# First tile of a factorized interaction kernel: b0 carried in w0's load, sums and rounding of the first weights moved to VectorE

## What was changed

- b0 (two numbers for each partition) was a load of its own on ScalarE's queue. It now stands in front of the first part of w0, in one load of 2056 bytes for each partition; that part has a tile of its own.
- Chunk 4 and chunks 5 and 6 of w0: the sum of chunk 4 was GpSimd's and is now VectorE's, so that VectorE makes both.
- The rounding of w1's first quad was ScalarE's, between its two roundings of h0. It is now VectorE's, ahead of the quad's split and of the splits of h0.
- Chunk 4 of layer 0 is done for the first tile and then, after that tile's chunks 5 and 6, for the second.
- In the first product, the matmul with w1's rest comes ahead of the one with h0's rest.

```diff
--- before.py
+++ after.py
@@ -44,7 +44,7 @@
 W0PARTS = [(0, 2), (2, 4), (4, NCH)]
 W0_BY_SCALAR = 2
 W0SUMS = [(0, 2, 0), (2, 4, 1), (4, 5, 2), (5, NCH, 2)]
-W0_BY_VECTOR = [0, 3]
+W0_BY_VECTOR = [0, 2, 3]
 PICKED_IN = [0, 1, 2, 2, 3, 3, 4]
 PICK_HIGH = 2
 
@@ -138,11 +138,11 @@
 ]
 W1_POOL = [2, 3, 4, 5, 7, 9]
 
-W1_ROUND_VECTOR = [3, 5]
+W1_ROUND_VECTOR = [0, 3, 5]
 W1_ROUND_STEP = [-1, -1, -1, 2, 2, 5, 6, 9, 9, 10]
 W1_SPLIT_STEP = [-1, -1, -1, -1, -1, 4, 8, 7, 13, 9]
 
-L0_BOTH = 5
+L0_BOTH = 4
 
 LOADS = [
     ["w1", 1],
@@ -164,7 +164,7 @@
 V_EARLY, S_EARLY = (len([s for s in STEPS[:EARLY_G_STEP + 1] if s in at]) for at in (V_AT, S_AT))
 
 
-def build(nc, xsel, xz, xn, xrow_in, w0pq, w1, w2, b0rows, b1rows, b2rows, y1, y2):
+def build(nc, xsel, xz, xn, xrow_in, w0pq, w1, w2, b1rows, b2rows, y1, y2):
     f32 = mybir.dt.float32
     f32r = mybir.dt.float32r
     ALU = mybir.AluOpType
@@ -215,7 +215,8 @@
         y2l = [sb(f"y2l{n}", [2 * HB, S]) for n in range(2)]
         y2m = [sb(f"y2m{n}", [2 * HB, S]) for n in range(2)]
         y2s = [sb(f"y2s{n}", [HB, S]) for n in range(2)]
-        b0c = sb("b0c", [P, 2])
+        w0first = sb("w0first", [P, 2 + 2 * S * W0PARTS[0][1]])
+        b0c = w0first[:, 0:2]
         b2r = sb("b2r", [P, S])
         times_d = sb("times_d", [P, HB])
 
@@ -249,7 +250,6 @@
         s_pick = sem("operands_picked")
         s_xa = sem("first_operands_loaded")
         s_xlast = sem("last_pairs_operands_loaded")
-        s_first = sem("b0_and_rows_loaded")
         s_w0r = sem("w0_last_chunk_rounded")
         s_w0c = sem("w0_last_chunk_split")
         s_zr = sem("last_pairs_rounded")
@@ -302,6 +302,16 @@
         def pair_columns(j):
             return slice(columns(2 * j).start, columns(2 * j + 1).stop)
 
+        def w0_home(part):
+
+            return w0ab[:, w0cols[part]] if part else w0first[:, 2:]
+
+        def load_w0(engine, part):
+
+            cols = slice(w0cols[part].start + (2 if part else 0), w0cols[part].stop + 2)
+            to = w0ab[:, w0cols[part]] if part else w0first[:, :]
+            engine.dma_start(to, run(w0pq, cols)).then_inc(s_w0in[part], 16)
+
         def run(dram, cols):
 
             return dram[P * cols.start:P * cols.stop].rearrange("(p n) -> p n", p=P)
@@ -405,7 +415,7 @@
 
             lo, hi, part = W0SUMS[n]
             c = slice(lo - W0PARTS[part][0], hi - W0PARTS[part][0])
-            halves = w0ab[:, w0cols[part]].rearrange("p (h c s) -> p h c s", h=2, s=S)
+            halves = w0_home(part).rearrange("p (h c s) -> p h c s", h=2, s=S)
             wait(s_w0in[part], 16)
             return engine.tensor_tensor(w0s[:, lo:hi, :], halves[:, 0, c, :], halves[:, 1, c, :], ALU.add)
 
@@ -455,7 +465,7 @@
             sp.dma_start(fsel, xsel).then_inc(s_fsel, 16)
             sp.dma_start(x[0][:, XA, :], x_run(0, XA, XA + 1)[:, 0, :]).then_inc(s_xa, 16)
             for n in range(W0_BY_SCALAR, len(W0PARTS)):
-                sp.dma_start(w0ab[:, w0cols[n]], run(w0pq, w0cols[n])).then_inc(s_w0in[n], 16)
+                load_w0(sp, n)
             for n in range(2):
                 sp.dma_start(wf[:, columns(n)], run(w1, columns(n))).then_inc((s_wfirst, s_win[0])[n], 16)
             for what, n in LOADS:
@@ -491,9 +501,8 @@
         @block.scalar
         def _(act):
             for n in range(W0_BY_SCALAR):
-                act.dma_start(w0ab[:, w0cols[n]], run(w0pq, w0cols[n])).then_inc(s_w0in[n], 16)
+                load_w0(act, n)
             act.dma_start(x[0][0:LR, XC, :], x_run(0, XC, XC + 1)[0:LR, 0, :]).then_inc(s_xlast, 16)
-            act.dma_start(b0c[:, :], b0rows).then_inc(s_first, 16)
 
             act.wait_ge(s_zero, 1)
             nc.scalar.activation(zero[:, :], zero[:, :], ACT.Identity)
@@ -526,9 +535,8 @@
             act.wait_ge(s_mk, 1)
             nc.scalar.activation(fselr[0:F, SEL:SEL + GN], first_fields[0:F, :], ACT.Copy).then_inc(s_xh, 1)
             nc.scalar.activation(fselr[0:F, SELECT[1]], selb[0:F, SELECT[1]], ACT.Copy).then_inc(s_sel[1], 1)
-            act.wait_ge(s_first, 16)
+            act.wait_ge(s_w0in[0], 16)
             round_h0(0, 0)
-            round_w1(0)
             round_h0(0, 1)
             for k in range(1, NQ):
                 if W1_ROUND_STEP[k] < 0:
@@ -587,6 +595,11 @@
                                                in1=h0h[g % 2][:, c].bitcast(f32), op0=ALU.add,
                                                op1=ALU.subtract).then_inc(s_h0l, 1)
 
+            def round_w1(k):
+
+                dve.wait_ge(*w1_loaded(k))
+                nc.vector.tensor_copy(wh[:, columns(k)], wf[:, columns(k)]).then_inc(s_whv, 1)
+
             def split_w1(k):
                 if k not in W1_POOL:
 
@@ -645,18 +658,18 @@
                     dve.wait_ge(s_zl, 1)
                 pairs(nc.vector, dve.wait_ge, 0, c).then_inc(s_z, 1)
 
-            sum_w0(nc.vector, dve.wait_ge, W0_BY_VECTOR[1]).then_inc(s_w0, 1)
-            dve.wait_ge(s_first, 16)
+            for n in W0_BY_VECTOR[1:]:
+                sum_w0(nc.vector, dve.wait_ge, n).then_inc(s_w0, 1)
+            round_w1(0)
+            split_w1(0)
+            dve.wait_ge(s_w0in[0], 16)
             split_h0(0, 0)
-            split_w1(0)
             split_h0(0, 1)
             for k in range(1, NQ):
                 if W1_SPLIT_STEP[k] < 0 and k not in W1_ROUND_VECTOR:
                     split_w1(k)
-            for k in W1_ROUND_VECTOR:
-
-                dve.wait_ge(*w1_loaded(k))
-                nc.vector.tensor_copy(wh[:, columns(k)], wf[:, columns(k)]).then_inc(s_whv, 1)
+            for k in W1_ROUND_VECTOR[1:]:
+                round_w1(k)
 
             dve.wait_ge(s_xc, 16)
             for u, (t, k) in enumerate(STEPS):
@@ -767,10 +780,10 @@
             def first_product(o, ah, al, bh, bl, rest_ready, low_ready):
 
                 nc.tensor.matmul(o, ah, bh, start=True, stop=False)
+                pe.wait_ge(*low_ready)
+                nc.tensor.matmul(o, ah, bl, start=False, stop=False)
                 pe.wait_ge(*rest_ready)
-                nc.tensor.matmul(o, al, bh, start=False, stop=False)
-                pe.wait_ge(*low_ready)
-                return nc.tensor.matmul(o, ah, bl, start=False, stop=True)
+                return nc.tensor.matmul(o, al, bh, start=False, stop=True)
 
             def product(o, ah, al, bh, bl, start=True, stop=True, rest_ready=None):
                 nc.tensor.matmul(o, ah, bh, start=start, stop=False)
@@ -963,14 +976,15 @@
 
     quads = [S * w for w in WIDE]
     pairs = [quads[n] + quads[n + 1] for n in range(0, NQ, 2)]
+    b0rows = np.stack([np.asarray(L0_rec_b0).reshape(S), np.arange(P) >= 2 * LR], axis=1).astype(np.float32)
+    w0parts = [np.stack([w0p[:, lo:hi], w0q[:, lo:hi]], axis=1).reshape(P, -1) for lo, hi in W0PARTS]
+    w0parts[0] = np.concatenate([b0rows, w0parts[0]], axis=1)
     shared = {
-        "w0pq": np.concatenate([np.stack([w0p[:, lo:hi], w0q[:, lo:hi]], axis=1).reshape(-1)
-                                for lo, hi in W0PARTS]),
+        "w0pq": np.concatenate([p.reshape(-1) for p in w0parts]),
         "w1": runs(np.asarray(L0_rec_w1).reshape(F, S, S).transpose(1, 0, 2).reshape(S, F * S),
                    quads[:2] + pairs[1:]),
         "w2": runs(np.asarray(L0_rec_w2).reshape(F, S, S).transpose(1, 0, 2).reshape(S, F * S),
                    pairs),
-        "b0rows": np.stack([np.asarray(L0_rec_b0).reshape(S), np.arange(P) >= 2 * LR], axis=1).astype(np.float32),
         "b1rows": np.broadcast_to(np.asarray(L0_rec_b1).reshape(S), (P, S)),
         "b2rows": b2rows,
     }
```

## The program it belongs to

```python
def _cin_forward(x, weights, biases):        # x: (512, 39, 16)
    x0 = x
    xk = x
    fields = [39, 128, 128]
    outs = []
    for idx in range(3):
        w = weights[idx].reshape(39, fields[idx], 128)
        out = einsum('bid,bjd,ijs->bsd', x0, xk, w) + biases[idx][None, :, None]
        outs.append(out)
        xk = out
    return sum(concatenate(outs[1:], axis=1), axis=-1)
```

## Where the time went without the edit

| what | us |
| --- | --- |
| median of 3 runs | 97.74 |
| lowest, highest of 3 | 89.23, 98.73 |
| the profiled execution, its own time | 89.75 |
| span of its slowest core (core 0) | 87.9 |
| spans of its 8 cores | 86.3 to 87.9 |
| TensorE matmul busy | 80.6 (92%) |
| VectorE, ScalarE, GpSimd busy | 63.8, 62.3, 60.4 |

### Its profile

How to read it: one execution, slowest core, us unless ns; L and a number is a source line. 1 busy time by engine, 2 the same in 40 slices (tenths; PEclk the granted TensorE clock), 3 DMA queues, 4 the chain that set the end, 5 groups by cost and what they waited for, 6 DMA issues and landing times.

```text
span 87.9 us, 1814 instructions; the slowest of 8 cores (86.3 to 87.9 us)
## 1 busy us (share of the span) xinstructions
PE 80.6 (92%) x556; PEld 64.1 (73%) x556; DVE 63.8 (73%) x171; ACT 62.3 (71%) x215; POOL 60.4 (69%) x60
## 2 busy tenths in 40 slices
PE   6999777789999999999999999999999999995970
PEld 2388644478888778888878888888888887974850
DVE  0178081636999999999999999856499754999411
ACT  0730167999999488974769966979999999960310
POOL 7004104999599999987988996973896899983000
DMA  1996899999941899993000000000000000000010
GB/s 13 284 218 149 273 318 331 342 338 321 345 161 15 280 331 246 308 380 142 4 0 7 0 0 0 0 0 4 0 4 0 0 0 0 7 0 0 0 30 7
DMA packets 4539, 10.67 MB, mean 121 GB/s; under 512 B 794, under 2 KB 1538, under 8 KB 4530
## 3 DMA queue, kind: packets, MB, share of 16 engines
q1 hardware_dynamic: 4048, 10.00, 35.7%
q10 hardware_dynamic: 482, 0.57, 2.7%
HBM read 10.50 MB, written 0.07 MB: 120 GB/s over the span
## 4 chain that ended last, share of the span: by engine, by line
PE 73%; DMA 12%; DVE 4%; ACT 4%; SPq 2%; issue 1%; DVEq 0%
DMA wf<-in_w 12%; PE banks L776 12%; PE banks L780 11%; PE banks L777 11%; PE bankh L800 9%; PE bankv L776 8%; PE bankv L777 8%; PE bankv L780 8%; ACT prod L558 3%; PE bankv L834 3%; DVE slots L696 2%; PE bankv L813 1%; DVE h L621 1%; SPq L460 1%; PE bankh L834 1%
## 5 line engine op out<-in xcount | busy, mean ns | idle before, releaser
L558 ACT ACTIVATE prod<-banks,xc 128x128 f32<-128x128 f32 x188 | 51.6, 419 | 4.0 <-PE banks L780 3.8
L759 POOL TENSOR_TENSOR slots<-slots,prod 128x512 f32<-128x512 f32 x20 | 26.0, 1300 | 3.1 <-ACT prod L558 1.4
L776 PE MATMUL banks<-wh,h0h 128*128 128x512 f32 (+1 forms) x48 | 20.7, 431 | 1.4 <-POOL wl L397 0.9
L696 DVE SCALAR_TENSOR_TENSOR slots<-bankv,xc,slots 128x128 f32<-128x128 f32 x72 | 19.7, 341 | 2.2 <-PE bankv L780 2.1
L780 PE MATMUL banks<-wh,h0l 128*128 128x512 f32 (+1 forms) x48 | 18.5, 386 | 0.0
L777 PE MATMUL banks<-wl,h0h 128*128 128x512 f32 (+1 forms) x48 | 18.4, 384 | 0.0
L696 DVE SCALAR_TENSOR_TENSOR slots<-bankv,xc,prod 128x128 f32<-128x128 f32 x44 | 12.4, 340 | 2.5 <-PE banks L780 0.9
L800 PE MATMUL bankh<-z,w0s 128*128 128x256 f32 (+1 forms) x50 | 13.5, 354 | 0.6 <-POOL w0s L410 0.6
L776 PE MATMUL bankv<-wh,h0h 128*128 128x512 f32 x31 | 13.8, 445 | 0.0
L621 DVE TENSOR_REDUCE h<-slots 128x128 f32<-128x1024 f32 (+2 forms) x8 | 12.3, 1543 | 1.1 <-POOL slots L759 1.1
L755 POOL TENSOR_TENSOR slots<-prod 128x512 f32<-128x512 f32 x8 | 10.3, 1291 | 3.1 <-ACT prod L558 3.1
(11 more groups left out here) (82 smaller groups left out, 91.8 us busy)
## 6 DMA issues: line engine op xcount, KB each, us to landing
wf<-in_w SPq DMA_DIRECT2D x4, 512.0 KB, 10.9
w2s<-in_w SPq DMA_DIRECT2D x4, 512.0 KB, 9.9
x<-in_xz SPq DMA_DIRECT2D x3, 512.0 KB, 12.0
x<-in_xz SPq DMA_DIRECT2D x3, 384.0 KB, 11.8
x<-in_xz SPq DMA_DIRECT2D x3, 256.0 KB, 11.7
prod<-in_w0pq ACTq DMA_DIRECT2D x2, 256.0 KB, 4.7
w2s<-in_w SPq DMA_DIRECT2D x1, 448.0 KB, 7.7
prod<-in_w0pq SPq DMA_DIRECT2D x1, 384.0 KB, 6.8
```

What stands on the lines that cost most here:

```text
L558: a = nc.scalar.activation(to[:, m // 2, :, m % 2], banks[s_place(S_AT[t, k]) % RING][:, lane], ACT.Copy, scale=xc[:, t, i:i + 1])
L696: nc.vector.scalar_tensor_tensor(out=part, in0=bankv[v_place(v) % RING][:, m * S:(m + 1) * S], scalar=xc[:, t, i:i + 1], in1=seed if n < a ...
L759: nc.gpsimd.tensor_tensor(sums, sums, second, ALU.add).then_inc(s_q, 1)
L776: nc.tensor.matmul(o, ah, bh, start=start, stop=False)
```

## Timing with the edit

The kernel now needs 0.73% less time.

The kernel after took 89.17 us in the median of 20 runs (88.79 to 98.17); the kernel before, in 20 runs beside it, 94.14 us (88.85 to 98.73). In part of the runs of either kernel some cores are granted a lower TensorE clock and the time is near 98 us, so the two medians mix both kinds, and all ratios and all spreads and means of timed runs leave those runs out. The ratio is 0.9927, with a 95% interval of 0.99 to 0.9955. On some 89.7 us that is 0.65 us off. The times are also closer together: 12 runs of after lie between 88.79 and 89.21 us.

The account below looks back on a forecast made before the run. The prediction took the kernel's start to be bound by loads, with front gains lost before quad 2; fewer b0 packets against longer w0 packets gave -0.1 us on 89.2 us, so 89.1 us, range 88.4 to 90.0 us.

Parts of the forecast that it names:

- The small rows: ScalarE's load queue: 128 small b0 packets fewer give at most 0.3 us, perhaps 0.1 us, the only gain reaching the end.
- The late load: Quad 2 of w1: TensorE gets there at 15.70 us after a late load; anything gained ahead becomes idle time there.
- The wait for b0: Before the first h0 rounding: removing the late wait for b0 moves that rounding from 10.69 to near 9.9 us.
- gains in front are absorbed: Start of the kernel up to quad 2: about 0.3 us is gained at the third matmul and lost again before quad 2.
- Layer 1's first matmul: First product, after the h0 rounding: its first matmul moves from 11.62 to about 10.9 us.
- VectorE's rounding of the first weights: Quad 0 of w1: the rounding waits for its load, near 10.5 us, and takes some 0.35 us before the split.
- The longer rows of w0: First w0 load: 2056-byte rows slow it, shift all loads behind it, quad 2 by 1 us; time ends at 90.2 us.

## Review

### Why the prediction was wrong

The main cause of the measured outcome, 0.65 us (ratio 0.9927, interval 0.99 to 0.9955), is that b0's own load is gone: 128 partitions of 8 bytes each, on ScalarE's queue. With that one part made in the kernel before, the ratio was 0.9904 (0.9869 to 0.9938). With the load added to the kernel after, where nothing waits for it but the end, it was 1.001 (0.9984 to 1.0035); with its same 1 KB as one row, 0.9911 (0.9879 to 0.9942).

**The small rows were priced as an average, and that is the step that failed.** The prediction allowed "at most 0.3 us, perhaps 0.1 us" for 128 small packets. As an average that holds: in the first 16 us ScalarE's queue took 12.9% of the 16 DMA engines' time before and 12.1% after (means of eight cores), or 0.13 us for each engine. But the cost is not spread evenly, and the sum of the prediction had no term for the slowest core. In some cores the loads slow down between 7 and 10 us, in core 0 of the kernel before to 176 GB/s where its other cores had 288 to 320, and the first weights behind them land late. There TensorE reached the third group of weights (quad 2) at 15.70 us; in the other seven cores it did at 13.97 to 14.95 us. Every core has its own such chance, and the time of the kernel is that of the slowest. In the pair of kernels that differ by this part alone, run beside each other, the mean span of all cores fell by 0.15 us (87.01 to 86.86), and that of the slowest core by 0.78 us (88.14 to 87.36): it pays in the spread, 0.62 us before and 0.35 us with b0 moved.

**The late load was seen and taken as given.** The prediction read from the slowest core that everything ahead of quad 2 is lost in the wait for its load. It did not compare with another core, such as core 3, where TensorE did not wait for that load at all, and so did not ask what made it late in this one. The spans by core, 86.3 to 87.9 us at one clock, already said that something differed.

**The wait for b0 was misread.** The prediction expected the first rounding of h0 near 9.9 us once the wait for b0 was gone. It started at 10.03 to 11.33 us in the eight cores of after. The profile of before names b0's load as what ended ScalarE's idle time before the first h0 rounding at 10.69 us in core 0. TensorE was just as late: it began the last chunks of layer 0 at 9.37 us, and in core 3 the rounding followed that start by 1.23 us with TensorE named as its releaser. In core 0 it followed by 1.32 us, so b0 held it back by 0.09 us. What held TensorE was GpSimd's sum of chunk 4, for which it idled 0.62 us in core 0 and 0.98 us in core 3. The sum took 0.69 to 1.05 us in the six cores where VectorE's own sum, with both inputs in SBUF, ran beside it, and 0.46 us in the other two. VectorE was busy in those two as well, but for nearly all of that time with products that read a bank of PSUM, where TensorE leaves its results. On VectorE the same sum then took 0.28 us. Timeline of the kernel before, core 0 (VectorE's sum there runs from 8.49 us for 0.42 us) and core 5:

```profile
8.53 0.69 POOL L410 TENSOR_TENSOR w0s<-prod 128x128 f32<-128x128 f32 x1 [1.06 <-DMA prod<-in_w0pq]
...
9.37 0.46 PE L800 MATMUL bankh<-z,w0s 128*128 128x128 f32 x2 [0.62 <-POOL w0s L410]
```

```profile
7.84 1.06 DVE L436 TENSOR_TENSOR z<-x,banks 128x256 f32<-128x256 f32 x3
...
8.46 0.46 POOL L410 TENSOR_TENSOR w0s<-prod 128x128 f32<-128x128 f32 x1 [1.01 <-DMA prod<-in_w0pq]
...
8.84 0.41 DVE L410 TENSOR_TENSOR w0s<-prod 128x256 f32<-128x256 f32 x1
```

The Trainium skill, GPSIMD Engine Reference, section "8. Key points", says that GpSimd shares its SBUF interfaces with VectorE and contends with its instructions that have two SBUF inputs; VectorE's sum is of that kind and its products with a PSUM bank are not, and the trace agrees by the 0.69 to 1.05 against 0.46 us.

**That gains in front are absorbed was right, but not where.** Layer 1's first matmul was forecast near 10.9 us; in the eight cores of after it started at 10.45 to 11.75 us, in core 3 at 10.83, 0.89 us earlier than before. That the forecast fits core 3 so closely is partly luck, as two errors cancel: the rounding of h0 came later than forecast (10.41 us in that core and not 9.9), and VectorE's rounding of the first weights earlier (9.41 us and not 10.5, as their load had landed by then). By the eighth step nothing of the gain was left in core 3 (17.49 against 17.45 us), and the span stayed (86.6 against 86.5 us). The forecast was that it is lost at the load of quad 2. In that core half of it was lost one quad earlier, where TensorE idled 0.42 us for VectorE's split of quad 1, the second group of weights (0.40 to 0.42 us in all eight cores of after; the trace of before names no such wait there in any core), and most of the rest at the x of the next two tiles, which landed at 16.34 us. With GpSimd's sum put back the ratio was 0.9928 (0.9888 to 0.9969), with ScalarE's rounding put back 0.9946 (0.9923 to 0.9968), and with all of the moved work put back, which leaves b0's move alone, 0.9904 (0.9869 to 0.9938): the moved work makes no difference beyond these intervals.

**The longer rows of w0** were the risk named on the other side, 90.2 us by a load that is 1 us later. It did not come: with rows of 2056 bytes and no load of 8-byte rows no core fell below 244 GB/s in 7 to 10 us.

**The size.** The forecast was -0.1 us and the measured change -0.65 us. The 89.1 us look right beside 89.17 us only because the forecast started from 89.2 us, the lowest of three runs; comparable runs of before are spread from 88.85 to beyond 90 us. A lowest run hides just the cost that comes and goes.

Left open: what makes a core's loads fall behind for three microseconds, and why only in some cores. The engines were not full of work then: they were busy 0.65 to 0.73 of the time from 7 to 10 us in the six cores that fell behind, and 0.85 or more in all others. The b0 load was in flight and took longest in such cores (in the kernel before 8.4 us from issue to landing in core 0 and 7.0 to 7.3 us in the others, with the load added to after 8.2 to 8.6 against 6.9 to 7.4 us), which shows that they go together, not the mechanism. Nor is it shown whether the number of rows, their size or the number of partitions matters. The Trainium skill, DMA: Bandwidth & Descriptors, section "Specifications", asks for at least 512 bytes in a transfer for the full rate; rows of 8 bytes are far below it. The ratios of 1.001 and 0.9911 can't show that rule, as the time is lost in other loads, not in these rows. Open too is why the kernel after with b0 in its own load again (0.9953, 0.9917 to 0.9989) came out better than the one with that load added (1.001, 0.9984 to 1.0035); the five runs of the first don't settle it.

### What to carry to other kernels

A load with a few bytes for each partition is not free just because it is small or because nobody waits for it, as this kernel shows: put its bytes in front of a large load that goes to the same partitions, or, where one partition can hold it, send it as one row. On several cores read the spans and the early DMA rate of every core, not of the slowest alone: where one core lags at the same clock, find what delayed it, since it sets the time, and here the mean of the cores moved by 0.15 us and the slowest by 0.78. And check a releaser against another core before a wait is booked on it.

### What the runs showed of the hardware

One unused 1 KB load of 128 rows among 10.7 MB of loads cost this kernel 0.8 to 1% of its time on eight cores (ratio 1.001 against 0.9927 without it and 0.9911 with one row). In the three profiled executions with a load of such rows 6 of 24 cores were down to 148 to 176 GB/s for three microseconds, where all 40 cores of the five without kept 244 to 321. The cost is not the engines' work on these rows: with them ScalarE's queue took 0.13 us more of each engine in the kernel before than in the one after, and 0.26 us more in the kernel after with the load added (means of eight cores).
